# Routing stage of a fused attention and mixture-of-experts kernel: another prefix chain, filler products on TensorE, gathers issued inside the stage, and down weights moved in pieces of 32 partitions

### What does this kernel compute?

```python
logits = x @ gate_w.T
probs = softmax(logits, axis=-1)
vals, idx = jax.lax.top_k(probs, TOP_K)           # TOP_K = 2, 16 experts
vals = vals / jnp.sum(vals, axis=-1, keepdims=True)
w = zeros((bs, 16)).at[rows, idx].set(vals)
gate_out = (x @ g.T).reshape(bs, 16, 112)
up_out = (x @ u.T).reshape(bs, 16, 112)
h = silu(gate_out) * up_out
out = einsum('bei,hei,be->bh', h, d.reshape(H, 16, 112), w)
x = x + out
```

### Which lines change?

The choice of experts is cut into three groups of tiles (0 to 7, 8 to 11, 12 to 15); the first is made between the router's own DVE work, the second behind it, the third in the routing stage. The mask is stored by expert instead of by tile, so that one scan instruction gives the prefix over tiles, with a factor of 0 at each expert's first tile; a second scan goes over experts. The ranking products read rounded fp32 operands instead of plain ones. The list is made in 8 parts of 4 tiles with 2 values instead of 16 parts of 2 tiles with 3 values, and its one-hot operands become plain fp32. PE gets products of the identity matrix with itself whose result nobody reads: 12, 40 and 16 of them. The row numbers are made ahead of the other lists, and POOL issues the first two gathers inside the routing stage. The down weights come in four pieces of 32, 32, 32 and 16 partitions for each quarter, from an array with contiguous rows of a quarter; three quarters are requested during the router, ahead of the last piece of the gate and up weights, and one in the routing stage. Zeroing of the spare output rows moves to the first stage.

```diff
+GROUPS = (0, 8, 12, NTILE)
+def load_down(sp, io, keep, i):
+    for first in range(0, INTER, 32):
+        last = min(first + 32, INTER)
+        sp.dma_start(keep["down"][first:last, bass.ts(i, NE // 4 * D)],
+                     io["down"][i * INTER + first:i * INTER + last, :]).then_inc(keep["down_in"], 16)
+def fetch_rows(pool, keep, i):
+    pool.indirect_dma_start(
+        out=keep["rows_x"][i % ROWS][:], out_offset=None, in_=keep["xn"][:, :],
+        in_offset=bass.IndirectOffsetOnAxis(ap=keep["row"][:, i:i + 1], axis=0)).then_inc(keep["rows_in"][i % ROWS], 16)
...
 # router, SP
                 for k in range(2, KC - 2):
                     load_gu(sp, io, keep, k)
+                for i, turned in ((1, 8), (2, EARLY), (0, NTILE - PAIR)):
+                    sp.wait_ge(t_ready, turned)
+                    load_down(sp, io, keep, i)
                 sp.wait_ge(t_ready, NTILE)
                 load_gu(sp, io, keep, 0)
...
 # router, DVE
-                    if n + 1 == NTILE:
+                    if n == NTILE - 5:
                         dve.wait_ge(prefer_made, 1)
-                        dve.wait_ge(b_done, CHOSEN_EARLY // PAIR)
-                        choose(dve, keep, 0, CHOSEN_EARLY)
+                        dve.wait_ge(b_done, GROUPS[1] // PAIR)
+                        choose(dve, keep, 0, 0)
+                    if n == NTILE - 3:
+                        choose(dve, keep, 0, 1)
+                dve.wait_ge(b_done, GROUPS[2] // PAIR)
+                choose(dve, keep, 1, 0)
+                choose(dve, keep, 1, 1)
...
 # routing stage
-        PART = NTILE // 8
-        HELD = 4
+        PART = NTILE // 4
+        HELD = 3
-        VALUES = 3
-        lane_hot = [sb(f"lane_hot{i}", [P, PART, SLOTS], F32R) for i in range(HELD)]
+        VALUES = 2
+        lane_hot = [sb(f"lane_hot{i}", [P, PART, SLOTS]) for i in range(HELD)]
-        listed = [sb(f"listed{i}", [P, PART, VALUES, COLS], F32R) for i in range(HELD)]
+        listed = [sb(f"listed{i}", [P, PART, VALUES, COLS]) for i in range(HELD)]
...
 # POOL
+                pool.wait_ge(rows_made, 1)
+                for i in range(ROWS):
+                    fetch_rows(pool, keep, i)
 # SP
-                for e in range(0, NE, 4):
-                    sp.dma_start(keep["down"][:, e * D:(e + 4) * D], io["down"][:, e * D:(e + 4) * D]).then_inc(keep["down_in"], 16)
-                sp.wait_ge(zero_out, 32)
+                load_down(sp, io, keep, 3)
 # PE
+                def busy(pe, times):
+                    for i in range(times):
+                        pe.matmul(ps_idle[:], keep["ident"][:], keep["ident"][:], start=True, stop=True)
+                busy(pe, 12)
                 pe.wait_ge(mask_done, 1)
-                pe.matmul(ps_r[:].rearrange("p t e -> p (t e)"), before[:], flat, start=True, stop=True)
-                pe.matmul(ps_c[:].rearrange("p t e -> p (t e)"), ones[:], flat, start=True, stop=True).then_inc(ranks_ready, 1)
+                pe.matmul(ps_c[:], keep["adder"][:], mask[:], start=True, stop=True).then_inc(ranks_ready, 1)
+                pe.matmul(ps_r[:], keep["ranker"][:], mask[:], start=True, stop=True).then_inc(ranks_ready, 1)
+                busy(pe, 40)
                 for n in range(PARTS):
...
                     mm.then_inc(hot_used, 1)
+                busy(pe, 16)
 # DVE
-                then(dve.memset(prefix[:, 0, :], 0.0))
-                then(dve.tensor_copy(prefix[:, 1:, :], ps_c[:, :NTILE - 1, :]))
-                while d < NTILE:
-                    then(dve.tensor_copy(there[:, :d, :], here[:, :d, :]))
-                    then(dve.tensor_tensor(there[:, d:, :], here[:, d:, :], here[:, :NTILE - d, :], ALU.add))
+                then(dve.tensor_tensor_scan(upto[:], keep["carry"][:], ps_c[:], 0.0, ALU.mult, ALU.add))
...
-                while d < NE:
-                    then(dve.tensor_copy(there[:, :d], here[:, :d]))
-                    then(dve.tensor_tensor(there[:, d:], here[:, d:], here[:, :NE - d], ALU.add))
+                then(dve.tensor_tensor_scan(ends[:], by_tile(keep["carry"][:])[:, 1, :], count[:], 0.0, ALU.mult, ALU.add))
...
                 dve.wait_ge(hot_used, PARTS)
+                then(dve.tensor_scalar(keep["row"][:], ps_l[:, 0, :NST], spare[:, 0:1], float(NT - 1), ALU.add, ALU.min))
+                dve.sem_inc(rows_made, 1)
```

More of the change, by code:

```diff
@@ L41 @@
 EARLY = 12
-CHOSEN_EARLY = 10
+GROUPS = (0, 8, 12, NTILE)
 FIRST_Q = 2
@@ L48 @@
 NST = (NT * TOPK + NE * (SLOTS - 1)) // SLOTS
+ROWS = 2
 EPS = 1e-5
@@ L101, in kv_stage @@
         pos = turns[:].bitcast(I32)
+        zeros = sb("zeros", [P, D // 4])
+        zeroed = sem("zeroed")
         freq = sb("freq", [P, 1])
@@ L177, in _ @@
                         store_keys(pair * 2 + half - 2, half)
+                sp.wait_ge(zeroed, 1)
+                for i in range(2):
+                    sp.dma_start(keep["rest"][i * P:(i + 1) * P, :].rearrange("p (a n) -> p a n", a=4),
+                                 zeros[:].unsqueeze(1).broadcast_to([P, 4, D // 4])).then_inc(keep["zero_out"], 16)
                 for half in range(2):
                     store_keys(NBLK - 2 + half, half)
+                sp.wait_ge(keep["zero_out"], 32)
             @block.scalar
@@ L227, in _ @@
             def _(pool):
+                pool.memset(zeros[:], 0.0).then_inc(zeroed, 1)
                 def lo(blk, half, j, i):
@@ L1097, in router_stage @@
         gate_in, gate_done, fold_done = sem("gate_in"), sem("gate_done"), sem("fold_done")
-        prefer_made = sem("prefer_made")
+        prefer_made, const_made = sem("prefer_made"), sem("const_made")
+        one, below = sb("one", [P, P]), sb("below", [P, P])
         t_ready, hi_done, lo_done, l_ready, l_done = (sem(n) for n in ("t_ready", "hi_done", "lo_done", "l_ready", "l_done"))
@@ L1178, in _ @@
                           allow_small_or_imprecise_dtypes=True).then_inc(prefer_made, 1)
+                pool.memset(one[:], 1.0).then_inc(const_made, 1)
+                pool.memset(keep["carry"][:], 1.0).then_inc(const_made, 1)
+                pool.wait_ge(const_made, 2)
+                pool.memset(keep["carry"][:].rearrange("p (e t) -> p e t", e=NE)[:, :, 0:1], 0.0)
+                pool.affine_select(out=below[:], in_=one[:], compare_op=ALU.is_gt, fill=0.0, base=0,
+                                   pattern=[[1, P]], channel_multiplier=-1).then_inc(const_made, 1)
+                pool.wait_ge(const_made, 3)
+                pool.tensor_tensor(keep["ranker"][:], below[:], one[:], ALU.subtract)
+                pool.tensor_tensor(keep["adder"][:], one[:], one[:], ALU.mult)
             @block.scalar
@@ L1222, in _, with choose @@
                                           ALU.subtract).then_inc(gate_done, 1)
-                    if n + 1 == NTILE:
+                    if n == NTILE - 5:
                         dve.wait_ge(prefer_made, 1)
-                        dve.wait_ge(b_done, CHOSEN_EARLY // PAIR)
-                        choose(dve, keep, 0, CHOSEN_EARLY)
-def choose(dve, keep, first, last):
-    n = [0 if first == 0 else CHOOSE_STEPS]
+                        dve.wait_ge(b_done, GROUPS[1] // PAIR)
[5 more added lines that the diff above has]
+                choose(dve, keep, 1, 1)
+def choose(dve, keep, group, c):
+    first, last = GROUPS[group], GROUPS[group + 1]
+    n = [group * CHOOSE_STEPS + c * 6]
     tiles = slice(first, last)
@@ L1242, in choose @@
     prefer = keep["prefer"][:].unsqueeze(1).broadcast_to(shape)
[L1243 to L1258, removed]
+    best, pick = keep["best"][c], keep["pick"]
+    chosen = keep["chosen"][:, c, tiles, :]
+    then(dve.tensor_reduce(best[:, tiles], logits, AX.X, ALU.max))
+    then(dve.tensor_tensor(key, logits, over_e(best), ALU.is_equal))
+    then(dve.tensor_tensor(key, key, prefer, ALU.mult))
+    then(dve.tensor_reduce(pick[:, tiles], key, AX.X, ALU.max))
+    then(dve.tensor_tensor(chosen, key, over_e(pick), ALU.is_equal))
+    if c == 0:
+        then(dve.scalar_tensor_tensor(logits, chosen, -3e38, logits, ALU.mult, ALU.add))
+    else:
+        then(dve.tensor_tensor(keep["mask"][:].rearrange("p (e t) -> p t e", e=NE)[:, tiles, :],
+                               keep["chosen"][:, 0, tiles, :], chosen, ALU.add))
+CHOOSE_STEPS = 12
 def route_stage(nc, io, keep):
@@ L1271, in route_stage @@
         mask, chosen = keep["mask"], keep["chosen"]
-        pos, prefix = (sb(n, every) for n in ("pos", "prefix"))
+        pos, upto = sb("pos", every), sb("upto", [P, NE * NTILE])
+        by_tile = lambda ap: ap.rearrange("p (e t) -> p t e", e=NE)
         at = sb("at", [P, TOPK, NTILE, NE])
@@ L1282, in route_stage @@
         token = sb("token", [P, NTILE])
-        before, ones = sb("before", [P, P]), sb("ones", [P, P])
         tiles_i = sb("tiles_i", [P, NE], I32)
-        count, base, end = sb("count", [P, NE]), sb("base", [P, NE]), sb("end", [P, NE])
+        count, begins, ends = sb("count", [P, NE]), sb("begins", [P, NE]), sb("ends", [P, NE])
```

(117 more changed lines are left out.)

24 lines of the change are left out of this document (6 added, 18 removed).

### Where does the old version spend its time?

How to read it: one execution, slowest core, us unless ns; L and a number is a source line. 1 busy time by engine, 2 the same in 40 slices (tenths; PEclk the granted TensorE clock), 3 DMA queues, 4 the chain that set the end, 5 groups by cost and what they waited for, 6 DMA issues and landing times. The chain is left out here.

```text
span 1162.7 us, 21651 instructions
## 1 busy us (share of the span) xinstructions
PE 1056.0 (91%) x7513; PEld 885.1 (76%) x7513; DVE 685.7 (59%) x1393; ACT 527.6 (45%) x1488; POOL 558.8 (48%) x771
## 2 busy tenths in 40 slices
PE   6998999999767999999999999996738999999995
PEld 5987778888556888888888888876627888888883
DVE  5686667663467688888888888855681222222221
ACT  5213122020188777777777777703332333333331
POOL 5431254353478666666666666610052444444442
PEclk9998999999988999999999999998858999999998
DMA  8733373437767757575564744169884888898885
GB/s 281 234 145 106 130 199 109 127 108 158 187 163 171 175 141 171 137 171 151 141 169 123 180 112 121 45 242 367 355 245 120 184 179 179 188 198 186 184 185 91
DMA packets 89726, 199.28 MB, mean 171 GB/s; under 512 B 8672, under 2 KB 50656, under 8 KB 87904
## 3 DMA queue, kind: packets, MB, share of 16 engines
q1 hardware_dynamic: 75328, 146.10, 44.1%
q0 software_dynamic: 13536, 49.29, 19.8%
q10 hardware_dynamic: 768, 2.62, 0.9%
HBM read 134.02 MB, written 63.96 MB: 170 GB/s over the span
## 5 line engine op out<-in xcount | busy, mean ns | idle before, releaser
L964 POOL TENSOR_SCALAR a_prob<-a_prob,a_inverse 128x256 f32<-128x256 f32 x512 | 245.7, 498 | 155.2 <-DVE a_inverse L976 155.2
L915 ACT ACTIVATE a_prob<-a_s,a_neg_max 128x256 f32<-128x256 f32 x512 | 236.6, 480 | 31.0 <-DVE a_neg_max L1044 30.8
L1044 DVE TENSOR_REDUCE a_neg_max<-a_s 128x4 f32<-128x1024 f32 x128 | 156.1, 1220 | 45.2 <-PE a_s L852 43.7
L1576 PE MATMUL e_g<-gu,e_x_t 128*128 x752 | 152.3, 356 | 2.2 <-ACT e_x_t L1621 2.2
L1576 PEld LDWEIGHTS e_g<-gu,e_x_t 128*128 128x128 f32 x752 | 140.5, 193 | 16.5 <-issue 16.1
L863 PE MATMUL a_t<-ident,a_prob 128*128 128x128 f32 x1024 | 136.3, 277 | 12.2 <-DVE a_prob_t L980 6.3
L863 PEld LDWEIGHTS a_t<-ident,a_prob 128*128 128x128 f32 x1024 | 116.3, 142 | 16.7 <-issue 9.6
L1546 POOL DMA_INDIRECT out<-e_y,kept_token x47 | 74.5, 1585 | 104.5 <-DMA out<-e_y,kept_token 78.6
L921 ACT COPY a_prob_t<-a_t 128x512 f32<-128x512 f32 x128 | 76.2, 595 | 74.2 <-PE a_t L863 74.2
L893 PE MATMUL a_o<-a_w_hi,a_c_hi 128*128 128x512 f32 x232 | 102.1, 440 | 8.2 <-POOL a_c_lo L951 7.4
L569 PE MATMUL q_q<-rounded,q_w_hi 128*128 128x512 f32 (+1 forms) x256 | 103.2, 403 | 5.4 <-DVE q_x_lo L604 3.9
(11 more groups left out here) (217 smaller groups left out, 1942.5 us busy)
## 6 DMA issues: line engine op xcount, KB each, us to landing
rounded<-q_scr SPq DMA_DIRECT2D x128, 256.0 KB, 6.1
gu<-gu SPq DMA_DIRECT2D x8, 1792.0 KB, 16.9
kv_raw<-ctx_t SPq DMA_DIRECT2D x16, 512.0 KB, 5.7
space<-x SPq DMA_DIRECT2D x16, 512.0 KB, 5.0
q_scr<-q_q_hi SPq DMA_DIRECT2D x32, 256.0 KB, 2.7
q_scr<-q_q_lo SPq DMA_DIRECT2D x32, 256.0 KB, 3.3
rounded<-k_scr SPq DMA_DIRECT2D x32, 256.0 KB, 8.5
a_x<-x SPq DMA_DIRECT2D x8, 1024.0 KB, 7.0
```

What stands on the lines that cost most here:

```text
L915: e = act.activation(prob[:, n % RING, r, :], ps_s[n % 2][:, r, :], ACT.Exp, bias=neg_max[:, n % RING, r:r + 1], accum_out=total[:, n % RI ...
L964: e = pool.tensor_scalar(prob[:, n % RING, r, :], prob[:, n % RING, r, :], inverse[:, n % RING, r:r + 1], 1.0, ALU.mult, ALU.mult)
L1044: dve.tensor_reduce(neg_max[:, n % RING, :], ps_s[n % 2][:], AX.X, ALU.max, negate=True).then_inc(max_done, 1)
L1576: mm = pe.matmul(ps_g[par][:].rearrange("p a b -> p (a b)"), x_t[par][:, k, :], gu[:, k, bass.ds(e * G, G)], start=k == 0, stop=k == KC - 1)
```

### How long did it take before?

| what | value |
| --- | --- |
| time, median of 3 runs | 1163.96 us (1163.74 to 1164.76) |
| time of the profiled execution | 1164.41 us |
| span of the profiled execution | 1162.7 us |
| PE busy | 1056.0 us, 91% of the span |
| DVE busy | 685.7 us, 59% |
| ACT busy | 527.6 us, 45% |
| POOL busy | 558.8 us, 48% |

### What happened to the run time?

The kernel now needs 0.83% more time.

The changed kernel takes 1174.52 us (median of 6 runs, 1172.27 to 1177.39) where the kernel before takes 1164.36 us (6 runs): a ratio of 1.0083, 95% interval 1.0061 to 1.0105. It is slower by 10 us, and the forecast was 15 us faster.

The account below looks back on a forecast made before the run. A serial chain of small steps from the router's end to the first expert was taken as the limit, PE only afterwards. Savings of 5.5 + 1 + 3.3 + 2 + 3.4 = about 15 us gave 1149.5 us, range 1145 to 1157.

Parts of the forecast that it names:

- The shorter chain gains 9.8 us: Routing stage up to the finished list: 5.5 us from ranking, prefixes and counts, 1 from the last choice, 3.3 from the list.
- 5.5 us for ranks and prefixes: Routing stage: ranking, prefixes and counts fall from 8.3 us to about 2.8, with two single-pass products and two scans.
- 1 for the choice of experts: Routing stage: the last choice of experts has fewer tiles in one group, estimated 1 us less.
- 3.3 for the list: Routing stage: making the list falls from 15.3 us to 12, with fewer, wider DVE steps and fewer POOL products.
- Weights still in the queue when the gathers start cost a microsecond or two: At the gathers' start: at 288 GB/s the queue still moves down weights, which may cost a microsecond or two.
- The gather stays at 4.5 us: Between list and first expert: the gather of token rows itself stays at about 4.5 us, giving no saving.
- Early gathers save 2 us, as no barrier stands between: Between list and gather: of 2.8 us about 2 go, since row numbers come first and no barrier stands between.
- A full clock saves 3.4 us in the first expert: First expert: PE kept busy holds 2.4 GHz, saving 2.4 us in its product and about 1 in the turning before.
- a clock that falls during the list: Rival, in the chain: clock still falls to 1.2 GHz, list ends near 869 us, time about 1167 us; no chance given.

### Why was the prediction wrong?

The main cause: the down weights moved by transfers of 32 partitions arrive at about 200 GB/s (197 measured from 840 to 855 us), half of the 422 GB/s of transfers of 128 partitions. They keep the DMA engines busy until about 878 us, and the gathers of token rows that the expert stage waits for share those engines: the first two took 18.1 and 24.7 us, where the first took 4.54 in the kernel before. With one transfer of 112 partitions for each quarter of the down weights and all else as changed, the time is 1166.08 us instead of 1174.52; with transfers of all 128 partitions it is 1156.72. With the pieces of 32 alone put into the kernel before, its time rises by 13 us, to 1177.84 us.

- **The shorter chain gains 9.8 us: right.** That was 5.5 us for ranks and prefixes, 1 for the choice of experts and 3.3 for the list. Measured from the start of the stage to the finished list: 31.3 us before, 22.0 after, 9.2 us gained. Ranks and prefixes took 2.2 us (836.34 to 838.54) instead of 8.3, a little better than said. The list took 12.8 us (842.29 to 855.12) instead of 15.3, a little worse than said.
- **Weights still in the queue when the gathers start cost a microsecond or two: wrong, and the step that failed.** The prediction carried the rate of 288 GB/s, at which transfers of 112 partitions arrived in the kernel before, over to pieces of 32. The pieces moved at 197 GB/s, and the gathers became 14 and 20 us longer. The weights themselves did land before the products that read them, as said (the last at 882.2 us, the first down product at 897.9). The width of a transfer in partitions was in the change and was not priced. The Trainium skill, SBUF — State Buffer, section "Door 1: The DMA port swizzle", says that partitions 0 to 31 reach 8 of the 16 ports on the DMA side and all 128 reach 16. The trace agrees: 197 and 422 GB/s. As many pieces cut by columns instead, 112 partitions each, moved at 288 GB/s, so it is neither the number nor the size of the transfers. Even then the gathers took 8.6 and 8.4 us, 4 more than in the kernel before: a microsecond or two was too little at 288 GB/s as well.
- **The gather stays at 4.5 us: wrong in this kernel, right where the DMA engines are free.** The first took 4.4 us and the second 5.8 when the weights came by transfers of 128 partitions.
- **Early gathers save 2 us, as no barrier stands between: wrong in sign.** The barrier at the end of the stage opened 0.3 us after the second early gather had landed, in the changed kernel (881.95 and 882.28 us) and with the weights in transfers of 128 partitions (869.65 and 869.98). PE, which needs only the first gather, waits for both. In the changed kernel the first had landed at 855.74 + 18.1 = 873.8 us, and PE began at 883.2. With the gathers issued behind the barrier again and all else as changed, the barrier opened near 859 us and the kernel took 1170.49 us, 4 us less than with the early ones. With transfers of 128 partitions it is 9.5 us from the finished list (861.72) to the first product that turns gathered rows (871.25), where the kernel before needs 7.4 (865.95 to 873.35).
- **A full clock saves 3.4 us in the first expert: wrong.** With the filler products PE was busy for 13.93 of 15 us in the list stretch and the granted clock was 1.00, where it had been 0.50, that is 2.4 instead of 1.2 GHz; no run takes the fillers out alone. But PE then stood at the barrier, the clock fell to 0.50, and the first expert's product took 5.24 us against 5.45 before, the turning ahead of it 1.91 against 1.98. With transfers of 128 partitions PE stood for only about 5.7 us, and the product still took 5.48. The rival that the prediction named, a clock that falls during the list, did not occur.

The sum, from the start of the stage to the first down product: 9.2 us gained to the list, 21.0 lost between the list and the first product that turns gathered rows (28.4 us, from 855.12 to 883.55, against 7.4), and some tenths gained behind it, which makes the measured 11.5 us. The stage began 1.6 us earlier; the span grew by 10.0. With transfers of 128 partitions the same sum reads 9.2 gained and 2.1 lost, 7.1 us less than before, and the measured time is 8 us below the kernel before. So without the failed step too the gain is about half of the forecast 15 us, since the early gathers and the clock give back none of the 5.4 us that they were to save.

What stays open: one transfer of 112 partitions moved at 230 GB/s from the new array and at some 290 from the old one, and no run tells why; and a barrier that does not wait for the gathers was not tried together with transfers of 128 partitions.

### What carries over to other kernels?

Before a chain is shortened, add up the bytes that have to arrive by its end: a gather that is issued earlier, while the DMA engines still work off other transfers, only shares them and need not land earlier. Of the two gathers, issued 4.5 us earlier here than behind the barrier, the first landed 4.8 us earlier (873.8 instead of 878.6 us) and the second no earlier (881.95 instead of 881.9). Price a transfer by a row of the same width in partitions and the same array, and fill up the rows to 128 where the bytes matter; here 14% more bytes arrived in about half the time of pieces of 32. An indirect DMA issued ahead of a barrier may be what the barrier waits for, so read in the trace when the barrier opens, not only when the DMA was issued.

### What was not expected of the hardware?

- The rate by the number of partitions of a transfer, at 16 KB for each partition: 32 partitions 197 GB/s, 112 partitions 230 (new array) and 288 (old array), 128 partitions 422. Pieces of 112 partitions with 4 KB for each, from the new array, moved at 288 GB/s too.
- A gather of 128 rows of 4 KB took 4.1 to 5.8 us with free DMA engines and 15.7 to 24.7 us beside weights that arrived in pieces of 32, although it was on a queue of its own.
- A barrier of all engines opened 0.3 to 0.4 us after the second of two gathers issued ahead of it had landed, in four kernels (882.28 us in the changed kernel, 874.87 with one transfer of 112 partitions, 873.65 with pieces by columns, 869.98 with 128 partitions). With the gathers behind it, it opened near 859 us, although weights were still arriving.
- The granted clock was back at 0.50 by the first product in the changed kernel with transfers of 128 partitions, although PE had stood for only 5.7 us behind a stretch in which it was busy for 4.85 of 5 us (clock 0.86 in the window from 865 to 870 us, 0.50 in the next).
